# Quantisation scalars of two tiles in one chain of two-column operations, with the orders of all engines remade

## What was changed

One function `quant(j)` takes the place of `quant_x` and `quant_y`. It makes the scalars of x of tile j and of y of tile j-3 in two columns of the same tiles. The loop gets three more steps, two memsets fill the columns that have no partner, and the orders of the calls are changed on all five engines.

```diff
-STEPS = PROJ_AT[-1] + 9
+STEPS = PROJ_AT[-1] + 12
+QUANT_AT = PROJ_AT + [PROJ_AT[-1] + 1, PROJ_AT[-1] + 2, PROJ_AT[-1] + 3]
...
+        def of_x(a, i):
+            return a[:, i % FBUF, 0:1]
+
+        def of_y(a, i):
+            return a[:, (i + 3) % FBUF, 1:2]
...
-            def quant_scalars(i, chain, top, norm, a, r, scale, step, unit):
-                c = slice(i % TBUF, i % TBUF + 1)
-                dve.tensor_scalar(a[:, c], top[:, c], norm[:, c], EPS_Q, ALU.mult, ALU.max).then_inc(chain, 1)
-                dve.wait_ge(chain, 4 * i + 1)
-                dve.reciprocal(r[:, c], a[:, c]).then_inc(chain, 1)
-                e = i % step.shape[1]
-                dve.tensor_scalar(step[:, e:e + 1], a[:, c], unit, 1.0 / 127.0, ALU.mult, ALU.mult).then_inc(chain, 1)
-                dve.wait_ge(chain, 4 * i + 2)
-                dve.tensor_scalar(scale[:, c], norm[:, c], r[:, c], 127.0, ALU.mult, ALU.mult).then_inc(chain, 1)
+            def quant(j):
+                if j < TILES:
+                    dve.wait_ge(amax_ready, j + 1)
+                    dve.wait_ge(norm2, 2 * j + 2)
+                if j >= 3:
+                    dve.wait_ge(amaxy_ready, j - 2)
+                    dve.wait_ge(norm3, 5 * (j - 3) + 5)
+                k = j % FBUF
+                dve.tensor_tensor(scaled[:, :], tops[:, k, :], norms[:, k, :], ALU.mult).then_inc(quanted, 1)
+                dve.wait_ge(quanted, 5 * j + 1)
+                dve.tensor_scalar(bounded[:, :], scaled[:, :], EPS_Q, None, ALU.max).then_inc(quanted, 1)
+                dve.wait_ge(quanted, 5 * j + 2)
+                dve.reciprocal(inverse[:, :], bounded[:, :]).then_inc(quanted, 1)
+                dve.scalar_tensor_tensor(out=steps[:, k, :], in0=bounded[:, :], scalar=1.0 / 127.0, in1=wstep[:, :],
+                                         op0=ALU.mult, op1=ALU.mult).then_inc(quanted, 1)
+                dve.wait_ge(quanted, 5 * j + 3)
+                dve.scalar_tensor_tensor(out=scales[:, k, :], in0=inverse[:, :], scalar=127.0, in1=norms[:, k, :],
+                                         op0=ALU.mult, op1=ALU.mult).then_inc(quanted, 1)
...
         @block.tensor
             for s in range(-1, STEPS):
+                for i in at(PROJ_AT, s - 7):
+                    ffn_out(i)
+                for b in at(NMAX_AT, 2 * s - 1):
+                    transpose_max(b)
+                for i in tile_at(s - 3):
+                    project_qk(i)
+                for n in at(MAX_AT, 2 * s):
+                    max_scores(n)
+                for i in at(PROJ_AT, s - 3):
+                    ffn_in(i)
+                for n in at(EXP_AT, 2 * s - 2):
+                    weigh_values(n)
                 for n in at(EXP_AT, 2 * s - 1):
                     weigh_values(n)
...
                 for n in at(EXP_AT, 2 * s):
                     exp_scores(n)
                 for i in at(PROJ_AT, s):
                     project_out(i)
...
                 for i in tile_at(s - 3):
                     project_v(i)
-                for i in at(PROJ_AT, s - 1):
-                    transpose_xr(i)
+                for i in tile_at(s - 2):
+                    transpose_xn(i)
                 for n in at(MAX_AT, 2 * s + 1):
                     max_scores(n)
-                for i in at(PROJ_AT, s - 7):
-                    ffn_out(i)
-                for i in tile_at(s - 2):
-                    transpose_xn(i)
+                for i in at(PROJ_AT, s - 6):
+                    transpose_yr(i)
+                for b in at(NMAX_AT, 2 * s):
+                    transpose_max(b)
                 for i in tile_at(s):
                     embed(i)
+                for i in at(PROJ_AT, s - 2):
+                    transpose_xr(i)
                 if s >= TILES + LATE:
                     keep_busy(s)
-                for i in at(PROJ_AT, s - 5):
-                    transpose_yr(i)
                 for n in at(EXP_AT, 2 * s + 1):
                     exp_scores(n)
-                for b in at(NMAX_AT, 2 * s):
-                    transpose_max(b)
-                for b in at(NMAX_AT, 2 * s + 1):
-                    transpose_max(b)
-                for i in tile_at(s - 2):
-                    project_qk(i)
-                for n in at(MAX_AT, 2 * s + 2):
-                    max_scores(n)
-                for i in at(PROJ_AT, s - 1):
-                    ffn_in(i)
-                for n in at(EXP_AT, 2 * s):
-                    weigh_values(n)
...
         @block.vector
             for s in range(-1, STEPS):
...
+                for j in at(QUANT_AT, s - 2):
+                    quant(j)
-                for i in at(PROJ_AT, s - 1):
-                    quant_x(i)
...
-                for i in at(PROJ_AT, s - 3):
-                    quant_y(i)
```

More of the change, by code:

```diff
@@ L93, in projection_steps @@
     for i in range(TILES):
-        steps.append(max(steps[-1] + 1 if steps else 0, (OUT_AT[final_image(i)] + -1) // 2))
+        steps.append(max(steps[-1] + 1 if steps else 0, (OUT_AT[final_image(i)] - 1) // 2))
     return steps
 PROJ_AT = projection_steps()
-STEPS = PROJ_AT[-1] + 9
+STEPS = PROJ_AT[-1] + 12
+QUANT_AT = PROJ_AT + [PROJ_AT[-1] + 1, PROJ_AT[-1] + 2, PROJ_AT[-1] + 3]
 def tile_at(s):
@@ L260, in build @@
         vpow = sb("vpow", [128, TBUF])
[L261 to L266, removed]
+        tops = sb("tops", [128, FBUF, 2])
+        norms = sb("norms", [128, FBUF, 2])
+        scaled = sb("scaled", [128, 2])
+        bounded = sb("bounded", [128, 2])
+        inverse = sb("inverse", [128, 2])
+        scales = sb("scales", [128, FBUF, 2])
+        steps = sb("steps", [128, FBUF, 2])
         yr = sb("yr", [128, FF])
@@ L483, in _ @@
             for s in range(-1, STEPS):
-                for b in at(NMAX_AT, 2 * s - 2):
+                for b in at(OUT_AT, 2 * s + 3):
+                    keep_rden(b)
+                if s == SUM_STEP - 4:
+                    load_ffn()
+                for i in tile_at(s):
+                    prepare(i)
+                for b in at(NMAX_AT, 2 * s - 2):
+                    place_max(b)
+                for i in at(PROJ_AT, s - 11):
+                    store(i)
+                for i in tile_at(s - 5):
+                    place_v(i)
+                for b in at(OUT_AT, 2 * s + 3):
+                    place_rec(b)
+                for b in at(NMAX_AT, 2 * s - 1):
                     place_max(b)
@@ L489, in _ @@
                     place_o(b)
-                for b in at(NMAX_AT, 2 * s - 1):
-                    place_max(b)
+                for b in at(OUT_AT, 2 * s + 5):
+                    place_o(b)
                 for i in tile_at(s - 4):
                     place_qk(i)
[L494 to L501, removed]
-                for b in at(OUT_AT, 2 * s + 4):
-                    keep_rden(b)
-                for i in at(PROJ_AT, s - 7):
[L505 to L508, removed]
+                for b in at(OUT_AT, 2 * s + 4):
                     keep_rden(b)
@@ L703, in _ @@
             for s in range(-1, STEPS):
+                for i in at(PROJ_AT, s - 7):
+                    ffn_out(i)
+                for b in at(NMAX_AT, 2 * s - 1):
+                    transpose_max(b)
[7 more added lines that the diff above has]
+                    weigh_values(n)
                 for n in at(EXP_AT, 2 * s - 1):
                     weigh_values(n)
+                if s == SUM_STEP + 1:
+                    weight_sums()
                 for n in at(EXP_AT, 2 * s):
@@ L816, in tanh_gate @@
                 act.wait_ge(ffin_ready, i + 1)
-                act.wait_ge(qx, 4 * i + 4)
+                act.wait_ge(quanted, 5 * (i + 1))
                 if i >= 2:
                     act.wait_ge(ag_ready, i - 1)
-                act.activation(th[:, i % 2, :], turn[:, bank_of["ffin", i] + 1, :], ACT.Tanh, scale=fxh[:, i % TBUF:i % TBUF + 1])\
+                act.activation(th[:, i % 2, :], turn[:, bank_of["ffin", i] + 1, :], ACT.Tanh, scale=of_x(steps, i))\
                     .then_inc(tanh_ready, 1)
@@ L876, in _ @@
             for s in range(-1, STEPS):
-                for i in at(PROJ_AT, s - 3):
-                    tanh_gate(i)
-                for n in at(EXP_AT, 2 * s - 4):
+                for i in at(PROJ_AT, s - 2):
+                    round_x(i)
+                for n in at(EXP_AT, 2 * s - 2):
                     copy_o(n)
                 for i in at(PROJ_AT, s - 2):
-                    round_x(i)
+                    even_x(i)
+                for n in at(EXP_AT, 2 * s - 1):
+                    copy_o(n)
@@ new lines, in _ @@
+                for n in at(EXP_AT, 2 * s):
+                    exps(n)
+                for i in tile_at(s - 3):
+                    copy_v(i)
+                for i in tile_at(s - 2):
+                    copy_xT(i)
+                for i in at(PROJ_AT, s - 5):
+                    round_y(i)
+                for i in at(PROJ_AT, s - 3):
+                    sum_squares(i)
```

(69 more changed lines are left out.)

52 lines of the change are left out of this document (15 added, 37 removed).

## What the kernel has to compute

```python
h = concat([cls_tok, cls_token, patches @ W_lin.T + b_lin])     # (64, 198, 192)
h = h + attention(layernorm(h))                                 # 12 heads of 16, rope, softmax
h = h + ffn(layernorm(h))

def activation_quant(x):
    scale = 127.0 / maximum(max(abs(x), axis=-1), 1e-5)         # one scalar for each token
    return clip(round(x * scale), -128, 127) / scale

def bitlinear(x, w, g):
    return activation_quant(rmsnorm(x, g)) @ weight_quant(w).T

up, gate = split(bitlinear(x, w_in, g_in))                      # 192 -> 2 x 512
out = bitlinear(silu(gate) * up, w_out, g_out)                  # 512 -> 192
```

## The kernel as it stood

| | |
|---|---|
| median of 3 runs | 1190.31 us (1190.08 to 1194.06) |
| profiled execution: its own time | 1195.66 us |
| its span | 1193.9 us |
| mean granted clock of TensorE | 0.989 |
| TensorE matmuls busy | 1135.8 us (95%), 12728 |
| TensorE weight loads busy | 886.6 us (74%) |
| VectorE busy | 957.7 us (80%), 2335 |
| ScalarE busy | 962.2 us (81%), 1843 |
| GpSimd busy | 904.4 us (76%), 1613 |
| chain that ended last | PE 83%, ACT 6%, DVE 4%, issue 3% |

### One profiled run, no edit

One profiled execution on the slowest core, in us unless ns is written; L12 is line 12 of the kernel. 1 busy time (PEld: TensorE's weight loads), 2 busy tenths in 40 slices (PEclk: granted clock), 3 DMA queues, 4 the chain that ended last, 5 costly groups with the idle time before them and its releaser, 6 DMA issues.

```text
span 1193.9 us, 37826 instructions
## 1 busy us (share of the span) xinstructions
PE 1135.8 (95%) x12728; PEld 886.6 (74%) x12728; DVE 957.7 (80%) x2335; ACT 962.2 (81%) x1843; POOL 904.4 (76%) x1613
## 2 busy tenths in 40 slices
PE   6788999999999999999999999999999999999888
PEld 6676777777777777777777777777777777776556
DVE  3555788888888888888888888898888888888785
ACT  2345788888888888888888888888888888888785
POOL 4845898888788888878778878888878888786364
PEclk9889999999999999999999999999999999999999
DMA  8524334443434444444434444444443544322110
GB/s 223 152 61 113 104 100 109 130 114 95 121 100 121 116 120 113 117 112 113 123 86 123 122 110 102 114 113 106 115 122 96 130 115 115 91 76 70 41 45 30
DMA packets 205042, 127.61 MB, mean 107 GB/s; under 512 B 58257, under 2 KB 204246, under 8 KB 204758
## 3 DMA queue, kind: packets, MB, share of 16 engines
q1 hardware_dynamic: 202928, 123.63, 39.7%
q10 hardware_dynamic: 1926, 1.58, 0.5%
HBM read 64.92 MB, written 10.64 MB: 63 GB/s over the span
## 4 chain that ended last, share of the span: by engine, by line
PE 83%; ACT 6%; DVE 4%; issue 3%; DMA 2%; POOL 1%; SPq 1%; POOLq 0%; ACTq 0%; DVEq 0%
PE turn L566 16%; PE score L628 14%; PE turn L650 10%; PE turn L679 7%; PE turn L596 7%; PE score L608 7%; ACT prob L789 5%; PE turn L637 5%; PE turn L658 4%; PE turn L697 3%; PE turn L659 2%; DVE nmax L973 2%; PE turn L548 2%; PE turn L576 2%; PE turn L687 2%
## 5 line engine op out<-in xcount | busy, mean ns | idle before, releaser
L973 DVE TENSOR_REDUCE nmax<-score 99x8 f32<-99x1584 f32 x192 | 347.3, 1809 | 143.3 <-PE score L608 143.1
L789 ACT ACTIVATE prob<-score 99x1584 f32<-99x1584 f32 x192 | 286.5, 1492 | 76.8 <-PE score L628 76.1
L566 PE MATMUL turn<-wlin,xp 128*128 128x192 f32 x1188 | 218.6, 336 | 8.9 <-DMA xp<-in_x 8.5
L566 PEld LDWEIGHTS turn<-wlin,xp 128*128 128x128 f32 x1188 | 198.8, 197 | 10.1 <-issue 9.6
L628 PE MATMUL score<-qkT 32*99 32x198 f32 x3072 | 179.9, 348 | 8.2 <-DVE nmax L973 8.1
L1168 POOL TENSOR_TENSOR yg<-early,gout 128x512 f32<-128x512 f32 x99 | 126.2, 1274 | 41.9 <-DVE early L1033 39.3
L628 PEld LDWEIGHTS score<-qkT 32*99 32x99 f32 x3072 | 116.5, 161 | 51.2 <-issue 42.0
L596 PE MATMUL turn<-xT,wqkv 96*128 96x128 f32 x1188 | 153.6, 279 | 0.0
L650 PE MATMUL turn<-prob,vaug 99*32 99x198 f32 x3072 | 151.3, 337 | 0.0
L596 PEld LDWEIGHTS turn<-xT,wqkv 96*128 96x128 f32 x1188 | 140.5, 192 | 8.5 <-issue 8.5
L650 PEld LDWEIGHTS turn<-prob,vaug 99*32 99x32 f32 x3072 | 90.1, 110 | 63.2 <-issue 39.8
(11 more groups left out here) (98 smaller groups left out, 2286.4 us busy)
## 6 DMA issues: line engine op xcount, KB each, us to landing
xp<-in_x SPq DMA_DIRECT2D x63, 588.0 KB, 5.0
qkT<-qkd SPq DMA_DIRECT2D x168, 96.0 KB, 2.3
orec<-rden_kept SPq DMA_DIRECT2D x192, 49.5 KB
out<-h SPq DMA_DIRECT2D x99, 96.0 KB, 1.9
tab<-joined SPq DMA_DIRECT2D x98, 96.0 KB, 2.5
onum<-osb SPq DMA_DIRECT2D x64, 99.0 KB, 2.5
vaug<-vt SPq DMA_DIRECT2D x30, 148.5 KB
onum<-osb SPq DMA_DIRECT2D x64, 49.5 KB, 2.1
```

The source lines that it names most:

```text
L566: last = pe.matmul(turn[:, k, 0:D], xp[:, c, place:place + TILE], wlin[:, c, :], start=(c == 0), stop=(c == KC - 1))
L789: act.activation(prob[:, :, 4 * g:4 * g + 4, :].rearrange("p t r n -> p r t n"), score[0:TT, :, 0:2 * TOKENS].rearrange("p r (t n) -> p r ...
L973: dve.tensor_reduce(nmax[:, b % 2, :, g:HEADS:GROUPS].rearrange("p t r -> p r t"), score[0:TT, :, 0:2 * TOKENS].rearrange("p r (t n) -> p ...
```

## A guess before measuring

The prediction took TensorE, busy 590.9 of 600 us, to bound the middle. From 1190.3 us it took 4 us for the new order and added 4 us of end filler: about 1190 us, range 1178 to 1208 us.

## Measured

Change in run time: +1.7%.

The changed kernel takes 1212.76 us (median of 4, 1205.77 to 1217.68) against 1191.21 us (median of 4, 1190.08 to 1194.06) for the kernel before, measured beside it. The ratio is 1.0173, 95% interval 1.0114 to 1.0232: slower by some 20 us. The profiled execution took 1209.86 us, with a span of 1208.0 us at a mean granted clock of 0.992. The two profiled executions differ by only 14 us, because that of before lies about 5 us above the median of its kernel: it spent 27 us in stretches at the lower clock, 17 of them in its first 124 us.

The account below looks back on a forecast made before the run.

Parts of the forecast that it names:

- The sum: 1190.3 - 4 + 4.: Whole kernel: 1190.3 us, less 4 us of TensorE idle time through the new order, plus 4 us of end filler, about 1190.
- the 4 us given back by the order: Steady work: the new order of calls returns 4 us of TensorE's whole idle time of some 17 us.
- the room that the 4 us came from: TensorE's whole idle time over the 980 us of steady work, put at some 17 us.
- None of it lies on the path: VectorE idled 85.4 us of 700 ahead of its row maxima.: VectorE's scalars: the 0.5 to 0.6 us saved per tile is off the path, as VectorE waits for TensorE.
- Five operations at about the same price make about 1.0 us.: VectorE's quantisation scalars: five operations take about 1.0 us a tile instead of about 1.56, so 0.5 to 0.6 us leaves.
- The filler makes TensorE end 4.0 us later.: Kernel's end: filler matmuls follow the last output matmuls in five steps instead of two, so TensorE ends 4.0 us later.
- I leave the rest of the drain unchanged.: Drain at the kernel's end: apart from the added filler no change; the last store can hide under the filler.
- The scalars of x now wait for tile j-3, but the sum over y is made well ahead.: VectorE's scalars of x: they come a step later and wait for tile j-3, whose sum over y is ready well ahead.
- The other side as it was forecast: TensorE waits for a bank or shared score buffer, 0.15 us in about 100 steps: 1209 us; slower by over 0.5%: 0.33.

## Afterwards

### Why the prediction was wrong

**The main cause of the 20 us is the new order of the calls, with the longer way of a tile that belongs to it.** With the scalars again in one-column operations and the last filler left out, the kernel still took 1207.07 us against 1190.10, 17 us more (ratio 1.0144, 1.0120 to 1.0168). The two-column operations alone are a small part. With the scalars back in one-column operations the kernel took 1210.18 us, within the scatter of the changed kernel's 1212.76 us; the 64 tiles from the residual of tile 20 to that of tile 84, the steady stretch, took 716.9 us after 719.8.

**"The sum: 1190.3 - 4 + 4."** The step that failed is the 4 us given back by the order: the order cost about 17. Only TensorE's side had been compared: a little more work behind the exponential scores, a little less behind the maximum scores. That wait did fall, from 7.4 to 0.2 us of idle time in 700. Even the room that the 4 us came from was read too large: at 9.1 us in 600 TensorE's idle time over 980 us is 14.8 us, not 17.

What had not been compared is what each call now stands beside on the other engines. Two such places were tried. The first is GpSimd's product with the gain (`yg<-early,gout`, 128x512), which moved to the start of the next step and there runs beside VectorE's operations with two SBUF inputs. Put back behind the rotation in the changed kernel, it took the steady stretch from 719.8 to 711.4 us, under the 713.6 of before. The second is the loop over two engines in each step: gated product on VectorE, projection on TensorE (its bank comes free with the gated product), residual on VectorE. Between gated product and residual the old order had 1.3 us of other work, the new one only the 0.68 us maximum over y. So VectorE waited 27.8 us of 700 there, where it had 1.1 us of idle time, and TensorE was idle 14.4 us ahead of the projection, where it had 2.0. With the call of 0.53 us that had left the gap moved back (and one-column scalars, no last filler), the kernel took 1202.80 us after 1207.07, and the steady stretch 714.4 us after 717.3. But these waits are no measure of the loss: with GpSimd's product moved back they were still 28.2 and 10.6 us, and the steady stretch was shorter than before the change.

**"None of it lies on the path: VectorE idled 85.4 us of 700 ahead of its row maxima."** The number was right, and the conclusion was not. VectorE was there first and waited ahead of 117 of 122 row maxima, so these started as soon as their scores were there. Changed, the idle time is 31.8 us in 87 waits, and TensorE's idle time in 600 us doubled, from 9.1 to 18.3. Idle time of an engine is room for more work only at the place where it stands.

**"Five operations at about the same price make about 1.0 us."** Unstopped they take 0.81 us, less than was forecast. On the chip they took 1.27 us in the mean, since 72 of 408 were stopped while GpSimd ran the product with the gain or the rounding of q and k. The size of this term was off by the stops. With one-column scalars these stops went, but part of them came back on the normalisation of the attention's output (646 to 711 ns in the mean) and on the gain over x (445 to 503 ns). That a stop can cost time was shown in the old order as well: with a second SBUF input in three of each four one-column operations the old kernel went from 1190.10 to 1211.53 us.

The Trainium skill, page SBUF — State Buffer, section Who interferes with whom, says that a VectorE instruction with two SBUF inputs contends with a GpSimd instruction that reads SBUF, for a pair of ports that is an exclusive lock. The traces agree: a one-column operation with two SBUF inputs, 0.14 us unstopped, took 1.10 us in the mean beside GpSimd's product, and 88 of its 98 long ones ended when that product ended. The same page lets `tensor_scalar` contend when it enters the mode with two ports. For that mode the page VectorE: DVE Perf Modes, section Mode 2×_2P, asks for operands in SBUF whose outermost dimension of more than one element is even, or odd and equal in source and destination. The traces fit: L1020, with two columns and one input, took up to 1.24 us and was stopped 19 times in 102, its one-column counterpart in 198 never. That L1020 ran in this mode is inferred from this.

**"The filler makes TensorE end 4.0 us later."** This held in the trace: 6.53 us of filler behind the last output matmuls after 2.63. Leaving it out gave 2.3 us between the medians in one pair of kernels and 3.1 us in the other, both less than the executions scatter.

**"I leave the rest of the drain unchanged."** From the last residual to the last store it grew by 4.7 us, up to 1.7 of it by the clock. The gain over x (128x192, two SBUF inputs) took 1.08 us in the mean there, after 0.41, because GpSimd's product with the gain now runs beside it. The groups from 1150 to 1180 us of the changed kernel:

```profile
L1002 DVE SCALAR_TENSOR_TENSOR u<-h,mv,gin 128x192 f32<-128x192 f32 x5 | 5.4, 1084 | 0.0
```

That is 3.4 us over five tiles, and this operation is part of the chain that ended last. But only the last of the five, 0.9 us longer than before, stands behind the last residual, so most of the 4.7 us is not explained by it. With the product moved back the gain over x took 0.41 us again and the drain grew to 29.7 us: the scalars of x waited there for the norm of y of tile j-3, which GpSimd makes later in that order (12.1 us of waits from 1163 to 1204 us).

**"The scalars of x now wait for tile j-3, but the sum over y is made well ahead."** In the steady stretch VectorE did not wait for it: 0.6 us in the whole trace. But ScalarE's rounding of y comes in the program ahead of the exponentials and now waits for the scalars of tile j+3. Behind the one empty step after the first tile, from 150 to 158 us, the waits are:

```profile
ACT yr L854 <- DVE scales L1026: 4.0, 1, 4.0
...
PE score L609 <- ACT prob L790: 3.1, 1, 3.1
```

That is 3.1 of the 5.8 us that were lost between tile 1 and tile 20. The granted clock then fell to 0.5 for 3.4 us, at 159.4 us, which is up to 1.7 us more.

**The other side as it was forecast** (TensorE waits for a bank, 0.15 us in each step, 1209 us) came near in time (1212.76 us), and its wait is in the trace: ahead of the projection TensorE waits for a bank for 18.5 us from 150 to 1080 us, 0.22 us in a step. But a part of that is luck. The sum of before plus 15 us of such waits is not what happened: the steady stretch lost 6.2 us, and the rest was lost where the pipeline fills and drains.

**Where the loss lies, and what stays open.** The stretches of the profiled executions in us, in brackets the us at the lower clock (a granted clock of 0.5). "One column" is the changed kernel with one-column scalars and no last filler (1207.07 us), and the line under it has the statistics of the embedded tile moved back ahead of the residual, too (1202.80 us). "Product moved back" is the changed kernel with that one GpSimd call moved (1209.16 us). The last line has both calls moved, no last filler, and the two-column scalars (1204.10 us).

```
                          start to   tile 1    tile 20    tile 84    to last    to the
                          tile 1     to 20     to 84      to 98      store      end
before                    123.5(17.1) 209.0(0)   713.6(0)  125.3(10.2) 20.1(0)    2.4
changed                   117.1(6.8)  214.8(3.4) 719.8(0)  125.2(6.8)  24.8(3.4)  6.3
one column                118.1(6.8)  216.8(6.8) 717.3(0)  124.7(6.8)  26.6(6.8)  2.4
one column + statistics   118.8(13.7) 215.3(6.8) 714.4(0)  122.7(3.4)  24.8(3.4)  2.4
product moved back        116.5(10.2) 214.7(6.8) 711.4(0)  127.6(10.2) 29.7(6.8)  6.3
product + statistics      118.7(13.7) 213.7(6.8) 712.0(0)  127.1(6.8)  30.0(6.8)  2.4
```

So the steady stretch is accounted for: in each of the last three lines it is level with before or shorter. What stays is 5 to 8 us between tile 1 and tile 20, 5 to 10 us from the last residual to the last store, and the clock. How much the clock takes can be estimated from each execution's span and mean granted clock, as span x (1 - clock). By that the kernel of 1207.07 us lost 14.9 us to the clock in the mean of its runs and the kernel before beside it 10.7, so about 4 of the 17 us. The kernel with the product moved back lost 18.3 us and the one before beside it 7.6, so about half of its 20.9 us. The clock and the longer drain are why 8.4 us gained in the steady stretch showed as 3.6 us between the medians. How much of the clock's part comes from the new order is not shown: in the three groups of its own runs the kernel before lost 7.6 to 11.6 us in the mean.

Not shown is which calls of TensorE's and ScalarE's order cost what remains. GpSimd's product moved back together with one-column scalars, which would free the drain from the single chain, was not run, nor was ScalarE's rounding of y moved by itself.

### What to carry to other kernels

Where several engines run fixed orders and TensorE is 98% busy, compare for each call that moves what the other engines run beside it, and not only what stands ahead of it on its own engine. Here one GpSimd call was worth 8.4 us of 720. An engine's summed idle time doesn't say that a call can move, and a wait that grew doesn't say what it costs: the loop of gated product, projection and residual kept its waits in the kernel with the fastest steady stretch. Merging two small VectorE chains into one with two columns buys fewer instructions, but it can change how an operation reads SBUF, and then its price is set by what GpSimd runs at that moment. Count the fill and the drain apart from the steady stretch: with GpSimd's product moved back the steady stretch was 2.2 us faster than before the change, and the stretch from the last residual to the last store 9.6 us slower. Compare the granted clock of the executions, too, before a difference of medians is put down to a call.

### What the runs showed of the hardware that was not expected

A VectorE operation on one column, 0.14 us unstopped, took 1.10 us in the mean over 62 tiles when it read two SBUF tensors and GpSimd ran its 128x512 product of 1.27 us beside it. The same value made by an operation with one SBUF tensor and a pointer scalar took 0.20 us at the same place in every tile. Reductions, reciprocals, and operations with one input in PSUM never grew beside GpSimd in the traces that were counted for it (the kernel before, the changed one, and the ones with one-column chains and with two SBUF inputs). Sixty-four tiles in the steady stretch, at a granted clock of 1.00, took 719.8 us, and 711.4 us with one GpSimd call moved: 1.2%, with the same matmuls. The changed kernel's executions scatter by 12 us, with a mean granted clock from 0.985 to 0.994: 1205.77 us at 0.994, 1217.68 at 0.987.

One gap in TensorE's work was followed by a lower clock each time. In seven traces with the new order (the changed kernel and every variant of it but the one with nearly all of VectorE's old order) TensorE stood idle for 2.2 to 3.1 us near 156 us, and the granted clock fell to 0.5 (1.2 GHz) for 3.4 to 10.2 us. The fall began between 155.9 and 159.4 us, late in that gap or up to 1.6 us behind it. The two traces with TensorE's old order have no gap of over 1 us from 130 to 200 us, and their clock stayed at 1.00 there.
